# Token stage of a convolution, attention and expert kernel: a root moved on Pool, gather indices computed a chunk ahead, sums by quarter, and another semaphore ahead of the router

## The chip, the cores and the metric

The kernel runs on one core of a Trainium2 chip. The metric is the device time of one execution in microseconds (us). Five engines take part, each with its own instruction stream, and they meet only at semaphores: PE (TensorE, matmuls and transposes), DVE (VectorE), ACT (ScalarE), POOL (GpSimd) and SP (SyncE, which here does nothing but issue DMAs). Pool issues DMAs too, those with a list of row indices (indirect DMAs).

## The reference, cut to what matters

Four images of 256 channels and 64x64 pixels pass a deformable convolution with batch norm and a relu, then an attention block over windows of 64 tokens, then a mixture of experts, in which each token goes to two of eight experts:

```python
logits = tokens @ router_w.T
probs = softmax(logits)
rw, re = top_k(probs, 2)
rw = rw / maximum(rw.sum(-1), 1e-12)
combine = zeros((N, 8)).at[arange(N)[:, None], re].set(rw)
out = tokens
for e in range(8):
    h = gelu(tokens @ w1[e] + b1[e])
    y = h @ w2[e] + b2[e]
    out = out + combine[:, e:e + 1] * y
```

The attention block has a layer norm ahead of it (called the first norm below) and one behind it, ahead of the router (the second norm). Everything is float32.

## The kernel before, in words

**Two stages.** The convolution stage takes the first 1790 us and is not touched. The token stage (`token_stage`) follows. It cuts the 4 x 4096 tokens into 32 chunks of 512, so 8 chunks to an image, and a chunk into 4 quarters of 128 tokens. There are three kinds of work: attention with the routing of a chunk (`att`), the expert matmuls on tiles of 128 gathered tokens (`exp`, 72 tiles to an image, 9 to a step), and the combination (`com`), which gathers the two expert results of each token and adds them, weighted, to the token. Experts of an image can begin only when all its chunks are routed, and the combination only when its experts are done. So step i (0 to 49) works on attention of chunk i, on expert tiles of step m = i - 9 and on the combination of chunk c = i - 18, as far as there are such. What runs in which steps:

| steps | work | trace, us |
|---|---|---|
| 0 to 8 (A) | attention only | 1790 to 2223.5 |
| 9 to 17 (B) | attention, experts | to 2710.8 |
| 18 to 31 (C) | attention, experts, combination | to 3458.7 |
| 32 to 40 (D) | experts, combination | to 3764 |
| 41 to 49 (E) | combination only, 9 chunks | to 3903.6 |

**What sets the order.** Each engine has a function `step(i)` in which its instructions are written out by hand; nothing is reordered later. `slot(0)` to `slot(8)` are the places between the pieces of attention at which an engine does its part of an expert tile. `j`, `i` and `par` name the chunk and the half of a double buffer.

**Pool** in a step: `add_x` (the two inputs of chunk i + 2 added, L1136), the eight gathers of the combination (`got<-results,cidx`, L1183, two for each quarter), `add_bo` (the output bias added to the kept input, L1160), then `inverse_root(1, i)` (the second norm's root, a power of -0.5, L1155), `first` (the token plus what the attention added, L1198, behind the second norm `ctok`), `inverse_root(0, i + 2)` (the first norm's root for two chunks ahead, L1155 too), and the scatter of the routed tokens to their experts' rows (`slots<-ctok,scat_idx`, L1143). Steps 8, 16 and 24 begin an image (`new_image`); there the scatter stands earlier.

**DVE** in a step: for the combination the four operations of the gather's index `cidx` (L1623 to L1633), first of all; `rmax` of the router's logits; the softmax of the scores in two halves, each with a `divide` behind ACT's exponential (L1262): the total (L1553), its inverse, and the product `prob<-prob,inverse` (L1555); `route`, which picks the two experts; behind slot 4 the eight sums of the combination (L1658 the first expert's row of each quarter, then L1662 the second's); `res<-ga,res` (L1562), the statistics of both norms, the norm `ctok` (L1489); `places`, which works out the row of each token at its experts (L1383 to L1403) and ends in `scat_idx`, whose last instruction raises `placed`.

**PE** ends a step with the router's matmul, `pf<-wr,tok_t` (L1915, 16 small matmuls). It waits for `tok_t` (the turned tokens, copied by ACT, L1345), and for `placed`, since both `places` and the router's logits live in the same tile of PSUM, `pf`: `places` reads the counts in columns 0 to 71, the logits go to columns from 128. The scores, the matmuls behind which the softmax stands, come next on PE.

**SP** issues for every expert tile the load of its tokens (L1068) and of its weights (L1069) and the store of a result 8 tiles back (L1075), and for a combined chunk the load of its base (`acc<-firsts`, L1104) and two stores of the output (L1084, L1085). The base is loaded when PE has turned the chunk before it.

The buffers `acc` and `got` are single: both hold one chunk. `cidx` has two columns, taken by `par`.

Of the kernel before, what the change touches and what calls it, by code (L numbers as in the profile page):

```python
# [20 lines left out]
ALU = mybir.AluOpType  # L21
ACT = mybir.ActivationFunctionType
AX_X = mybir.AxisListType.X

P = 128
# [10 lines left out]
IMG_CHUNKS = N // CHUNK  # L36
# [8 lines left out]
E = 8  # L45
HG = 4
PAIRS = HEADS // 2
TOP_K = 2
# [685 lines left out]
def token_stage(nc, x, conv, d, out, keep):  # L734
# [34 lines left out]
    with ExitStack() as ctx:  # L769
# [6 lines left out]
        def sem(name):  # L776
            return ctx.enter_context(nc.semaphore(name))
# [153 lines left out]
        comb_ready = sem("comb_ready")  # L931

        ranked = sem("ranked")
        place_order = sem("place_order")
        placed = sem("placed")
        scattered = [sem(f"scattered{i}") for i in range(2)]
# [41 lines left out]
        def has_input(i):  # L978

            return i + 2 < STEPS  # L980
# [143 lines left out]
        def _(pool):  # L1124
# [31 lines left out]

            def add_bo(j, par):
                pool.wait_ge(n1_ready, j + 1)
                for u in range(SUBS):
                    last = pool.tensor_tensor(res[:, par, u, :], xt[:, u, :], bo[:, :], ALU.add)  # L1160
                last.then_inc(bo_added, 1)
# [10 lines left out]
            def step(i, par):  # L1172
                att, exp, com, m, c = stages(i)
                new_image = starts_image(i)
                if att and has_input(i):
                    add_x(i + 2, par)
                if com:
                    if starts_image(c):
                        all_results(c // IMG_CHUNKS + 1)
                    pool.wait_ge(cidx_ready, c + 1)  # L1180
                    for u in range(SUBS):
                        for k in range(TOP_K):
                            pool.indirect_dma_start(got[:, k, u, :], None, results[c // IMG_CHUNKS % KEPT],  # L1183
                                                    bass.IndirectOffsetOnAxis(cidx[:, par, k * SUBS + u:k * SUBS + u + 1], 0))\
                                .then_inc(got_in[u], 16)
                if att and has_front(i):
                    add_bo(i + 1, 1 - par)
                if new_image and has_routes(i):
                    scatter(i - 1, 1 - par)
                    pool.wait_ge(padded, i // IMG_CHUNKS)  # L1190
                    for e in range(E):
                        pool.indirect_dma_start(slots, bass.IndirectOffsetOnAxis(pad_idx[:, e:e + 1], 0),
                                                zero[:, :], None).then_inc(pads_out, 16)
                if att:
                    inverse_root(1, i)
                    pool.wait_ge(n2_ready, i + 1)
                    at_least(pool, first_out, i * 16)
                    pool.tensor_tensor(first[:, :], res[:, par, :, :].rearrange("p u c -> p (u c)"),  # L1198
                                       tok[:, par, :, :].rearrange("p u c -> p (u c)"), ALU.add)\
                        .then_inc(first_ready, 1)  # L1200
                    if has_input(i):
                        inverse_root(0, i + 2)
                    if not new_image:
                        scatter(i - 1, 1 - par)

# [150 lines left out]
        def _(dve):  # L1356
# [13 lines left out]
            def places(i, par, img):  # L1370
# [12 lines left out]
                dve.wait_ge(ranked, i + 1)  # L1383
                before_ = pf[:, 0:SUBS * E].rearrange("p (u e) -> p u e", e=E)
                chained(dve.tensor_tensor(place[:, :, :], before_, over_u(filled[:, :]), ALU.add))
                dve.tensor_tensor(filled[:, :], filled[:, :], pf[:, 64:64 + E], ALU.add)
                chained(dve.tensor_tensor(place[:, :, :], place[:, :, :], over_u(region[:, img % 2, :]), ALU.add))  # L1387
                chained(dve.tensor_tensor(place[:, :, :], place[:, :, :], sel[:, :, :], ALU.mult))
                dve.tensor_reduce(high[:, :], place[:, :, :], AX_X, ALU.max)
# [167 lines left out]
            def second_norm(i, par):  # L1557
# [4 lines left out]
                backed(i, dve.tensor_tensor(flat, ga_all, flat, ALU.add))  # L1562
                norm_stats(1, i, res[:, par, :, :], backed)

            def routed_on(i, ins):
                ins.then_inc(route_order, 1)
                dve.wait_ge(route_order, rorder.next(i))
# [35 lines left out]
            def step(i, par):  # L1603
# [12 lines left out]
                    if exp:  # L1616
                        expert_slot(m, t, m % 2, who)

                if com:
                    which, image = c, c // IMG_CHUNKS  # L1620

                    mine = (P, TOP_K * SUBS, E)
                    ins = dve.tensor_tensor(region_of[:, :, :], row_hist[:, which, :].unsqueeze(2).broadcast_to(mine),  # L1623
                                            region[:, image % 2, :].unsqueeze(1).broadcast_to(mine), ALU.is_ge)
                    ins.then_inc(cidx_order, 1)
                    dve.wait_ge(cidx_order, 3 * c + 1)
                    dve.tensor_tensor(region_of[:, :, :], region_of[:, :, :],
                                      shrink[:, image % KEPT, :].unsqueeze(1).broadcast_to(mine), ALU.mult)\
                       .then_inc(cidx_order, 1)
                    dve.wait_ge(cidx_order, 3 * c + 2)  # L1630
                    dve.tensor_reduce(shift_by[:, :], region_of[:, :, :], AX_X, ALU.add).then_inc(cidx_order, 1)
                    dve.wait_ge(cidx_order, 3 * c + 3)
                    dve.tensor_tensor(cidx[:, par, :], row_hist[:, which, :], shift_by[:, :], ALU.subtract)\  # L1633
                       .then_inc(cidx_ready, 1)
                if routes:
                    take_logits(i - 1)
                if att:
# [13 lines left out]
                if routes:  # L1651
                    route(i - 1)
                slot(4)
                if com:
                    dve.wait_ge(acc_in, (c + 1) * 16)
                    for u in range(SUBS):
                        dve.wait_ge(got_in[u], (c + 1) * 32)
                        dve.scalar_tensor_tensor(acc[:, u, :], got[:, 0, u, :], gate_hist[:, c, u:u + 1], acc[:, u, :],  # L1658
                                                 ALU.mult, ALU.add).then_inc(acc_half, 1)
                    for u in range(SUBS):  # L1660
                        dve.wait_ge(acc_half, c * SUBS + u + 1)
                        dve.scalar_tensor_tensor(acc[:, u, :], got[:, 1, u, :], gate_hist[:, c, SUBS + u:SUBS + u + 1],  # L1662
                                                 acc[:, u, :], ALU.mult, ALU.add).then_inc(acc_done, 1)
                if routes and new_image:
                    places(i - 1, 1 - par, (i - 1) // IMG_CHUNKS)
                if front:
# [29 lines left out]
        def _(pe):  # L1696
# [115 lines left out]
            def step(i, par):  # L1812
# [15 lines left out]
                def turn_out(v):  # L1828
                    pe.wait_ge(acc_done, c * SUBS + 2 * v + 2)
                    at_least(pe, out_kept, c * 2 + v)  # L1830
                    if routes:

                        pe.wait_ge(placed if new_image else route_in, i)
                    for h in range(HALVES):
                        for u in (2 * v, 2 * v + 1):
                            at = h * 256 + (u % 2) * P
                            last = turn(pf[:, at:at + P], acc[:, u, h * P:(h + 1) * P])
                    last.then_inc(out_turned, 1)
# [68 lines left out]
                if att:  # L1907
# [1 line left out]
                    if com:  # L1909
                        pe.wait_ge(out_kept, (c + 1) * 2)  # L1910
                    if routes:
                        pe.wait_ge(placed, i)
                    for u in range(SUBS):
                        for h in range(HALVES):
                            last = pe.matmul(pf[:, 128 + u * E:128 + (u + 1) * E], tok_t[:, h, u * P:(u + 1) * P],  # L1915
# [113 lines left out]
```

## Time and profile before

| | us |
|---|---|
| median of three runs | 3906.96 |
| lowest and highest of them | 3903.76, 3908.46 |
| the profiled execution | 3905.79 |
| its span in the trace | 3903.6 |
| busy in the span: PE, DVE, POOL, ACT | 3257.7, 2898.1, 1988.5, 1733.2 |

How the rows further down are read. A line of the timeline gives the start (us from the span's start), the length (us), engine, line, operation, the tile written and those read with their shapes, "xN" where N instructions stand together, and in brackets how long the engine sat idle before it and what ended that. A line of the table by stretches gives the stretch, its length, then for PE, weight loads, DVE, ACT and POOL busy time and instructions, the granted clock of TensorE (1.00 is 2.4 GHz, 0.50 is 1.2 GHz), the share of the DMA engines and the GB/s that they moved. A line of the chain gives start, length and the instruction. SPq is SP's own queue: the time in which it issues a DMA.

### The profile page before, as it was taken

How to read it: one execution, taken by the hardware profiler on the slowest of the kernel's cores; microseconds unless marked ns; L12 is line 12 of the kernel's file. 1: busy time of each engine (PE TensorE's matmuls, PEld its weight loads, DVE VectorE, ACT ScalarE, POOL GpSimd, SP SyncE). 2: the span in 40 equal slices, each digit the busy share in tenths (PEclk: the TensorE clock that was granted, in tenths of full speed). 3: DMA queues.
4: the chain of work that ended last, by engine and by line, in shares of the span. 5: the costliest groups of instructions: out<-in, count | busy, mean ns of one | idle time of the engine just before them, and what ended most of it. 6: DMA issues, size and time to landing. Idle time of an engine off the chain costs nothing.

```text
span 3903.6 us, 70706 instructions
## 1 busy us (share of the span) xinstructions
PE 3257.7 (83%) x21394; PEld 2522.8 (65%) x21394; DVE 2898.1 (74%) x7338; ACT 1733.2 (44%) x3521; POOL 1988.5 (51%) x1974
## 2 busy tenths in 40 slices
PE   5899889998999888876777699998999899967741
PEld 2667667766777666654555577776777677756631
DVE  3988998999898999974777677766777687752222
ACT  2555555554555555542333244443445344433310
POOL 2666666666666766752333433334444544442234
PEclk9999999999999999997888799998999899989975
DMA  6999999999999999972111244435555555557754
GB/s 227 401 410 411 391 392 411 411 401 374 411 411 406 407 402 400 404 298 91 55 55 55 94 145 139 143 122 158 179 176 178 166 183 163 168 162 224 232 177 135
DMA packets 454653, 992.02 MB, mean 254 GB/s; under 512 B 76340, under 2 KB 253940, under 8 KB 453128
## 3 DMA queue, kind: packets, MB, share of 16 engines
q0 software_dynamic: 192000, 675.39, 44.7%
q1 hardware_dynamic: 262280, 312.11, 25.3%
q8 instruction: 179, 2.93, 0.3%
q14 instruction: 194, 1.59, 0.1%
HBM read 825.79 MB, written 161.52 MB: 253 GB/s over the span
## 4 chain that ended last, share of the span: by engine, by line
PE 21%; DVE 15%; issue 5%; ACT 4%; POOL 4%; SPq 3%; DMA 2%; ACTq 0%; DVEq 0%; POOLq 0%
PE ga L1777 3%; PE ph L1715 3%; PE fa L1767 3%; PE py L1724 3%; PE ga L1884 3%; PE pf L1915 2%; DVE ln_stats L1478 2%; POOL got L1183 2%; PE ga L1871 1%; DVE prob L1555 1%; DMA results<-ys 1%; DVE place L1387 1%; PE fa L1698 1%; DVE prob L1548 1%; DVE top L1547 1%
## 5 line engine op out<-in xcount | busy, mean ns | idle before, releaser
L351 POOL DMA_INDIRECT rows<-table,idx_all x1152 | 1100.9, 956 | 596.5 <-DVE mixed_sb L523 350.3
L684 PE MATMUL ps_conv<-sampled,weights 128*128 128x256 f32 x4608 | 1092.7, 380 | 0.0
L523 DVE SCALAR_TENSOR_TENSOR ps_acc<-rows,wts_all,ps_acc 128x256 f32<-128x256 f32 x2304 | 955.4, 481 | 137.3 <-ACT ps_acc L379 112.0
L684 PEld LDWEIGHTS ps_conv<-sampled,weights 128*128 128x128 f32 x4608 | 832.8, 191 | 89.7
L379 ACT ACTIVATE ps_acc<-rows,wts_all 128x256 f32<-128x256 f32 x1152 | 534.4, 476 | 620.4 <-DMA rows<-table,idx_all 440.1
L671 PE MATMUL ps_turn<-ident,mixed_sb 128*128 128x128 f32 x2304 | 370.3, 283 | 153.2 <-DVE mixed_sb L523 140.5
L523 DVE SCALAR_TENSOR_TENSOR mixed_sb<-rows,wts_all,ps_acc 128x256 f32<-128x256 f32 x1152 | 497.9, 473 | 0.0
L671 PEld LDWEIGHTS ps_turn<-ident,mixed_sb 128*128 128x128 f32 x2304 | 253.3, 141 | 345.6 <-DVE mixed_sb L523 298.3
L1155 POOL TENSOR_TENSOR ln_rs<-ln_var,c_power 128x4 f32<-128x4 f32 x64 | 65.8, 1028 | 692.2 <-DVE ln_var L1484 692.1
L1183 POOL DMA_INDIRECT got<-results,cidx x256 | 252.4, 986 | 294.2 <-DVE cidx L1633 223.0
L1724 PE MATMUL py<-w,hid_t 128*128 x1152 | 314.2, 396 | 95.5 <-DVE ys L1367 51.2
L386 ACT ACTIVATE sampled<-ps_turn 128x512 f32<-128x512 f32 x576 | 335.0, 582 | 121.3 <-PE ps_turn L671 120.7
L1143 POOL DMA_INDIRECT slots<-ctok,scat_idx x256 | 264.5, 1033 | 166.6 <-DVE scat_idx L1403 98.2
L1367 DVE TENSOR_TENSOR ys<-py,b 128x256 f32<-128x256 f32 x288 | 121.4, 422 | 304.6 <-PE py L1724 156.5
L1715 PE MATMUL ph<-xs_t,w 128*128 128x128 f32 x2304 | 318.5, 283 | 33.0 <-ACT hid_t L1233 33.0
L1715 PEld LDWEIGHTS ph<-xs_t,w 128*128 128x128 f32 x2304 | 291.1, 198 | 42.2 <-issue 42.1
L1724 PEld LDWEIGHTS py<-w,hid_t 128*128 128x128 f32 x1152 | 202.4, 196 | 126.6 <-issue 109.9
L1233 ACT ACTIVATE hid_t<-ph,b 128x128 f32<-128x128 f32 x576 | 180.3, 363 | 175.3 <-PE ph L1715 153.1
L1749 PE MATMUL fa<-nrm_t,wqk 128*128 128x512 f32 x512 | 235.5, 603 | 25.2 <-ACT qt L1250 14.2
L1225 ACT ACTIVATE xs_t<-pt 128x256 f32<-128x256 f32 x288 | 110.3, 383 | 181.1 <-PE pt L1698 180.4
L1749 PEld LDWEIGHTS fa<-nrm_t,wqk 128*128 128x128 f32 x512 | 96.6, 192 | 130.2 <-issue 93.8
L1777 PE MATMUL ga<-kdiag,qt 128*64 128x256 f32 x1024 | 170.5, 487 | 0.8 <-DVE prob L1548 0.8
(187 smaller groups left out, 4434.6 us busy)
## 6 DMA issues: line engine op xcount, KB each, us to landing
w<-in_w SPq DMA_DIRECT2D x288, 256.0 KB, 3.3
xs<-slots SPq DMA_DIRECT2D x288, 128.0 KB, 2.1
results<-ys SPq DMA_DIRECT2D x288, 128.0 KB, 3.1
table<-tok SPq DMA_DIRECT2D x68, 512.0 KB, 8.7
rows<-table,idx_all POOLq DMA_INDIRECT x1152, 11.6
raw<-in_x SPq DMA_DIRECT2D x8, 2048.0 KB, 11.1
conv_raw<-conv_sb SPq DMA_DIRECT2D x32, 512.0 KB, 7.8
firsts<-first SPq DMA_DIRECT2D x32, 512.0 KB
```

The lines of the kernel that those rows point to most:

```text
L351: pool.indirect_dma_start(rows[:, g % RING, :], None, tables[b], bass.IndirectOffsetOnAxis(idx_all[:, par, r, j, q, t:t + 1], 0))\
L379: act.activation(ps_acc[:, g % (2 * ACCS), :], rows[:, g % RING, 0:C], ACT.Copy, scale=wts_all[:, par, r, j, q, t, 0:1]).then_inc(scaled, 1)
L386: act.activation(sampled[:, pair % FILES, :, :].rearrange("p h n -> p (h n)"), ps_turn[:, pair % TURNS, :], ACT.Copy).then_inc(filed, 1)
L523: ins = dve.scalar_tensor_tensor(mixed_sb[:, g % (2 * MIX), :] if corner == CORNERS - 1 else ps_acc[:, g % (2 * ACCS), :], rows[:, g % RIN ...
L671: last = pe.matmul(ps_turn[:, pair % TURNS, at:at + P], mixed_sb[:, g % (2 * MIX), h * P:(h + 1) * P], ident[:, :], is_transpose=True, sta ...
L684: last = pe.matmul(ps_conv[:, s % 2, m, :], weights[:, t, h, m * P:(m + 1) * P], sampled[:, pair % FILES, h, :], start=(t == 0 and h == 0 ...
L1143: pool.indirect_dma_start(slots, bass.IndirectOffsetOnAxis(scat_idx[:, par, k, u:u + 1], 0), tok[:, par, u, :], None).then_inc(scattered[p ...
L1183: pool.indirect_dma_start(got[:, k, u, :], None, results[c // IMG_CHUNKS % KEPT], bass.IndirectOffsetOnAxis(cidx[:, par, k * SUBS + u:k * ...
L1715: last = pe.matmul(ph[:, f * P:(f + 1) * P], w1[:, r, h, f * P:(f + 1) * P], xs_t[:, (par + t + 1) % 2, h, :], start=(h == 0), stop=(h == ...
L1724: last = pe.matmul(py[:, 0:C], hid_t[:, (par + t) % 2, f, :], w2[:, f, e, :], start=(f == 0), stop=(f == HALVES - 1))
L1749: last = pe.matmul(fa[:, n, :], wqk[:, h, cols], nrm_t[:, h, :], start=(h == 0), stop=(h == HALVES - 1))
L1777: last = pe.matmul(ga[64 * side:64 * side + 64, u % 2, g * 256:g * 256 + 256], qt[:, g, cols], kdiag[:, g, :, cols], start=True, stop=True)
```

## The change

There are five edits, all in the token stage.

1. Pool's `inverse_root(0, i + 2)` stands directly behind `inverse_root(1, i)`, ahead of the wait for the second norm and of `first`.
2. `add_bo` waits, in addition, for `first` of two chunks back (Pool's own).
3. The four operations of the index are a function, `combine_index`, and DVE runs them behind slot 4, ahead of the sums, for the next chunk; in step 18, the first with a combination, for chunk 0 and chunk 1. Pool's gathers of a quarter wait for the sums of that quarter of the chunk before (`acc_done`).
4. The eight sums are interleaved by quarter.
5. The router's matmul on PE, and the turning of the output in steps that begin an image, wait for a new semaphore, `ranks_read`, which the second operation of `places` raises, instead of `placed`, which the last one raises.

```diff
             def add_bo(j, par):
                 pool.wait_ge(n1_ready, j + 1)
+                at_least(pool, first_ready, j - 1)
...
                     for u in range(SUBS):
+                        at_least(pool, acc_done, (c - 1) * SUBS + u + 1)
                         for k in range(TOP_K):
                             pool.indirect_dma_start(got[:, k, u, :], None, results[c // IMG_CHUNKS % KEPT],
-                                                    bass.IndirectOffsetOnAxis(cidx[:, par, k * SUBS + u:k * SUBS + u + 1], 0))\
+                                                    bass.IndirectOffsetOnAxis(cidx[:, c % 2, k * SUBS + u:k * SUBS + u + 1], 0))\
...
                 if att:
                     inverse_root(1, i)
+                    if has_input(i):
+                        inverse_root(0, i + 2)
                     pool.wait_ge(n2_ready, i + 1)
...
-                    if has_input(i):
-                        inverse_root(0, i + 2)
...
                 chained(dve.tensor_tensor(place[:, :, :], before_, over_u(filled[:, :]), ALU.add))
-                dve.tensor_tensor(filled[:, :], filled[:, :], pf[:, 64:64 + E], ALU.add)
+                dve.tensor_tensor(filled[:, :], filled[:, :], pf[:, 64:64 + E], ALU.add).then_inc(ranks_read, 1)
...
                 slot(4)
+                if com and c == 0:
+                    combine_index(0)
+                if com and c + 1 < STEPS:
+                    combine_index(c + 1)
                 if com:
                     dve.wait_ge(acc_in, (c + 1) * 16)
...
-                        pe.wait_ge(placed if new_image else route_in, i)
+                        pe.wait_ge(ranks_read if new_image else route_in, i)
...
                     if routes:
-                        pe.wait_ge(placed, i)
+                        pe.wait_ge(ranks_read, i)
```

`combine_index(c)` holds the same four operations that stood at the head of a step, with `cidx[:, c % 2, :]` as their target.

Pool, one step of stage C with a scatter at its end, in the kernel before (what stands in brackets is what the instruction waits for; `var_ready1` belongs to the first norm and `var_ready2` to the second):

```order
L1136 TENSOR_TENSOR xl<-xl,yl 128x1024 [waits relued]
L1183 DMA got<-results,cidx 128x256 [waits cidx_ready]
L1183 DMA got<-results,cidx 128x256 x7
L1160 TENSOR_TENSOR res<-xt,bo 128x256 [waits n1_ready]
L1160 TENSOR_TENSOR res<-xt,bo 128x256 x3
L1155 TENSOR_TENSOR ln_rs<-ln_var,c_power 128x4 [waits var_ready2]
L1198 TENSOR_TENSOR first<-res,ctok 128x1024 [waits first_out,n2_ready]
L1155 TENSOR_TENSOR ln_rs<-ln_var,c_power 128x4 [waits var_ready1]
L1143 DMA slots<-ctok,scat_idx 67584x256 [waits placed]
```

The same step in the changed kernel, from the gathers on:

```order
L1186 DMA got<-results,cidx 128x256 [waits acc_done,cidx_ready]
L1186 DMA got<-results,cidx 128x256
L1186 DMA got<-results,cidx 128x256 [waits acc_done]
L1186 DMA got<-results,cidx 128x256
L1162 TENSOR_TENSOR res<-xt,bo 128x256 [waits first_ready,n1_ready]
L1162 TENSOR_TENSOR res<-xt,bo 128x256 x3
L1156 TENSOR_TENSOR ln_rs<-ln_var,c_power 128x4 [waits var_ready2]
L1156 TENSOR_TENSOR ln_rs<-ln_var,c_power 128x4 [waits var_ready1]
L1203 TENSOR_TENSOR first<-res,ctok 128x1024 [waits first_out,n2_ready]
L1144 DMA slots<-ctok,scat_idx 67584x256 [waits placed]
```

The gathers now have a wait for each quarter (here the last two quarters are shown), and both roots stand ahead of `first`.

DVE behind slot 4 of a step in stage C, before:

```order
L1367 TENSOR_TENSOR ys<-py,b 128x256
L1658 SCALAR_TENSOR_TENSOR acc<-got,gate_hist,acc 128x256 [waits got_in0,acc_in]
L1658 SCALAR_TENSOR_TENSOR acc<-got,gate_hist,acc 128x256 [waits got_in1]
L1658 SCALAR_TENSOR_TENSOR acc<-got,gate_hist,acc 128x256 [waits got_in2]
L1658 SCALAR_TENSOR_TENSOR acc<-got,gate_hist,acc 128x256 [waits got_in3]
L1662 SCALAR_TENSOR_TENSOR acc<-got,gate_hist,acc 128x256 [waits acc_half] x4
L1515 TENSOR_TENSOR vdiag<-fa,bv 64x16x32 [waits v_ready]
```

And in the changed kernel:

```order
L1370 TENSOR_TENSOR ys<-py,b 128x256
L1572 TENSOR_TENSOR region_of<-row_hist,region 128x64
L1576 TENSOR_TENSOR region_of<-region_of,shrink 128x64 [waits cidx_order]
L1580 TENSOR_REDUCE shift_by<-region_of 128x8 [waits cidx_order]
L1582 TENSOR_TENSOR cidx<-row_hist,shift_by 128x8 [waits cidx_order]
L1666 SCALAR_TENSOR_TENSOR acc<-got,gate_hist,acc 128x256 [waits got_in0,acc_in]
L1666 SCALAR_TENSOR_TENSOR acc<-got,gate_hist,acc 128x256 [waits got_in1]
L1671 SCALAR_TENSOR_TENSOR acc<-got,gate_hist,acc 128x256 [waits acc_half]
L1666 SCALAR_TENSOR_TENSOR acc<-got,gate_hist,acc 128x256 [waits got_in2]
L1671 SCALAR_TENSOR_TENSOR acc<-got,gate_hist,acc 128x256 [waits acc_half]
L1666 SCALAR_TENSOR_TENSOR acc<-got,gate_hist,acc 128x256 [waits got_in3]
L1671 SCALAR_TENSOR_TENSOR acc<-got,gate_hist,acc 128x256 [waits acc_half] x2
```

The four operations of the index came from the head of the step to a place ahead of the sums, and a quarter's second sum follows soon behind its first. PE's order is the same as before; only the semaphore of the router's matmul is another one.

## Rows read from the trace of the kernel before

**Rows 1.** Table by stretches, stages D and E:

```profile
3458.70:3764.00 305.30, 211.51 (x1254) 179.70 (x1254) 84.55 (x274) 92.85 (x266) 92.13 (x96) 0.92 0.68 208
3764.00:3903.60 139.60, 19.81 (x72) 12.87 (x72) 37.97 (x106) 10.75 (x18) 68.59 (x72) 0.50 0.46 140
```

**Rows 2.** Timeline, end of step 2 (stage A):

```profile
1929.82 1.02 ACT L1345 ACTIVATE tok_t<-ga 128x1024 f32<-128x1024 f32 x1 [6.91 <-PE ga L1698]
...
1932.37 3.55 PE L1915 MATMUL pf<-wr,tok_t 128*128 128x8 f32 x16 [2.58 <-DVE scat_idx L1403]
```

**Rows 3.** Timeline, end of step 21 and step 22 (stage C):

```profile
2916.03 1.38 DVE L1489 TENSOR_SCALAR ctok<-res,ln_mv,ln_rs 128x256 f32<-128x256 f32 x4
...
2919.82 1.01 POOL L1155 TENSOR_TENSOR ln_rs<-ln_var,c_power 128x4 f32<-128x4 f32 x1
2919.94 0.19 DVE L1388 TENSOR_TENSOR place<-place,sel 128x32 f32<-128x32 f32 x1
...
2922.04 2.07 PE L1915 MATMUL pf<-wr,tok_t 128*128 128x8 f32 x16 [1.50 <-DVE scat_idx L1403]
...
2932.51 1.04 ACT L1262 ACTIVATE prob<-prob 128x1024 f32<-128x1024 f32 x1
2932.85 2.38 POOL L1136 TENSOR_TENSOR xl<-xl,yl 128x1024 f32<-128x1024 f32 x1
...
2935.13 1.23 DVE L1555 TENSOR_TENSOR prob<-prob,inverse 128x1024 f32<-128x1024 f32 x1
...
2961.81 1.22 DVE L1562 TENSOR_TENSOR res<-ga,res 128x1024 f32<-128x1024 f32 x1 [1.49 <-PE ga L1884]
```

**Rows 4.** Timeline, end of step 10 and step 11 (stage B):

```profile
2327.57 1.92 PE L1915 MATMUL pf<-wr,tok_t 128*128 128x8 f32 x16
...
2336.42 1.04 ACT L1262 ACTIVATE prob<-prob 128x1024 f32<-128x1024 f32 x1
...
2338.03 2.37 POOL L1136 TENSOR_TENSOR xl<-xl,yl 128x1024 f32<-128x1024 f32 x1
...
2339.04 2.48 DVE L1555 TENSOR_TENSOR prob<-prob,inverse 128x1024 f32<-128x1024 f32 x1
```

**Rows 5.** Table by stretches, the scores behind those two routers:

```profile
2329.50:2331.50 2.00, 2.00 (x17) 1.29 (x18) 1.12 (x4) 0.00 (x0) 1.47 (x2) 1.00 0.76 267
2924.10:2927.40 3.30, 3.30 (x17) 1.84 (x16) 1.35 (x5) 0.00 (x0) 2.39 (x4) 0.55 0.47 168
```

**Rows 6.** What the router's line waited for: us in all, times:

```profile
  DVE scat_idx L1403: 43.1, 25
```

**Rows 7.** Timeline, two chunks of stage E:

```profile
3809.37 0.94 POOL L1183 DMA_INDIRECT got<-results,cidx  x1 [4.97 <-DVE cidx L1633]
...
3818.13 0.95 POOL L1183 DMA_INDIRECT got<-results,cidx  x1 [0.30 <-issue]
...
3820.89 0.48 DVE L1658 SCALAR_TENSOR_TENSOR acc<-got,gate_hist,acc 128x256 f32<-128x256 f32 x1 [1.94 <-DMA got<-results,cidx]
...
3822.88 0.22 DVE L1623 TENSOR_TENSOR region_of<-row_hist,region 128x64 f32<-128x64 f32 x1
...
3824.08 0.95 POOL L1183 DMA_INDIRECT got<-results,cidx  x1 [5.00 <-DVE cidx L1633]
```

**Rows 8.** DMA issues: count, KB each, median us from issue to landing:

```profile
acc<-firsts SPq DMA_DIRECT2D x32, 512.0 KB, 4.6
```

**Rows 9.** Chain of the token stage, the last gather's DMA:

```profile
3892.34 2.68 DMA got<-results,cidx
```

**Rows 10.** Timeline, SP's queue in stage D:

```profile
3606.38 0.47 SPq L1075 DMA_DIRECT2D results<-ys  x1
...
3609.29 0.47 SPq L1075 DMA_DIRECT2D results<-ys  x1
...
3616.57 2.29 SPq L1085 DMA_DIRECT2D out<-final  x1
```

**Rows 11.** Waits of SP's queue from 3530 to 3764: us, times, longest:

```profile
SPq L1075 <- DVE ys L1367: 16.7, 13, 3.2
```

More of the change, by code:

```diff
@@ L933, in token_stage @@
         ranked = sem("ranked")
+        ranks_read = sem("ranks_read")
         place_order = sem("place_order")
@@ L1563, in second_norm, with combine_index @@
                 norm_stats(1, i, res[:, par, :, :], backed)
+            def combine_index(c):
+                which, image = c, c // IMG_CHUNKS
+                mine = (P, TOP_K * SUBS, E)
+                ins = dve.tensor_tensor(region_of[:, :, :], row_hist[:, which, :].unsqueeze(2).broadcast_to(mine),
+                                        region[:, image % 2, :].unsqueeze(1).broadcast_to(mine), ALU.is_ge)
+                ins.then_inc(cidx_order, 1)
+                dve.wait_ge(cidx_order, 3 * c + 1)
+                dve.tensor_tensor(region_of[:, :, :], region_of[:, :, :],
+                                  shrink[:, image % KEPT, :].unsqueeze(1).broadcast_to(mine), ALU.mult)\
+                   .then_inc(cidx_order, 1)
+                dve.wait_ge(cidx_order, 3 * c + 2)
+                dve.tensor_reduce(shift_by[:, :], region_of[:, :, :], AX_X, ALU.add).then_inc(cidx_order, 1)
+                dve.wait_ge(cidx_order, 3 * c + 3)
+                dve.tensor_tensor(cidx[:, c % 2, :], row_hist[:, which, :], shift_by[:, :], ALU.subtract)\
+                   .then_inc(cidx_ready, 1)
             def routed_on(i, ins):
@@ L1617, in slot @@
                         expert_slot(m, t, m % 2, who)
[L1619 to L1634, printed above, removed]
                 if routes:
@@ L1653, in step @@
                 slot(4)
+                if com and c == 0:
+                    combine_index(0)
+                if com and c + 1 < STEPS:
+                    combine_index(c + 1)
                 if com:
                     dve.wait_ge(acc_in, (c + 1) * 16)
[L1656 to L1663, printed above, removed]
+                    for u in range(SUBS + 1):
+                        if u < SUBS:
+                            dve.wait_ge(got_in[u], (c + 1) * 32)
+                            dve.scalar_tensor_tensor(acc[:, u, :], got[:, 0, u, :], gate_hist[:, c, u:u + 1],
+                                                     acc[:, u, :], ALU.mult, ALU.add).then_inc(acc_half, 1)
+                        if u > 0:
+                            v = u - 1
+                            dve.wait_ge(acc_half, c * SUBS + v + 1)
+                            dve.scalar_tensor_tensor(acc[:, v, :], got[:, 1, v, :],
+                                                     gate_hist[:, c, SUBS + v:SUBS + v + 1],
+                                                     acc[:, v, :], ALU.mult, ALU.add).then_inc(acc_done, 1)
                 if routes and new_image:
```

## The prediction

> **What bounds the kernel now.** I read the table by stretches first. It separates the stages, and they have different limits, so one figure for the whole kernel would mislead. Edits 1 and 5 act in stages A to C. Edits 3 and 4 act from step 18 on and matter most in E. In E no engine is busy for even half of the time: POOL for 68.59 of 139.60 us, DVE for 37.97, PE for 19.81 [rows 1]. That is a loop of waits, and the timeline names it. Pool stands 4.97 and 5.00 us idle ahead of the first gather of a chunk, and what ends it is the index, which DVE makes behind the sums of the chunk before. From one chunk's first gather to the next are 3824.08 - 3809.37 = 14.71 us [rows 7].
>
> For A to C I went to the wait ahead of the router. Of 28 router matmuls that wait for `placed` (32 less those of steps 0, 8, 16 and 24), 25 show idle time that the last operation of `places` ends, 43.1 us in all [rows 6]. In A the other input, `tok_t`, is ready at 1929.82 + 1.02 = 1930.84, and the matmul starts at 1932.37, so the gate costs at most 1.53 us [rows 2]. In C PE has been idle for 1.50 us [rows 3].
>
> **Edit 5, the router's gate.** The new semaphore rises on the second operation of `places`. The fourth, L1388, starts at 2919.94, while PE ran out of other work at 2922.04 - 1.50 = 2920.54 [rows 3]. So the new gate is open when PE arrives, and the router starts 1.50 us earlier. What comes of that is decided behind it, and two things can change it.
>
> The first is the clock. Where the router followed 1.50 us of idle time, its scores ran at a granted clock of 0.55, near the 1.2 GHz level. Where PE came to the router without idle time, they ran at 1.00, 2.4 GHz [rows 5]. From the router's start to the end of the first exponential are 2932.51 + 1.04 - 2922.04 = 11.51 us in the first case [rows 3] and 2336.42 + 1.04 - 2327.57 = 9.89 us in the second [rows 4]. Without the idle time I expect the second.
>
> The second is Pool's `add_x`. It hangs on `placed`, behind the scatter, and doesn't move. The product L1555 takes 1.23 us when it starts clear of it [rows 3], and 2.48 us when it starts inside it [rows 4]. In C, 1.50 + 1.62 = 3.12 us earlier puts L1555 at 2932.01, ahead of `add_x` at 2932.85, and the whole 3.12 is kept. With the clock still low, 1.50 earlier is 2933.63, inside `add_x` (2932.85 to 2935.23). It would be held until about 2935.23, where it starts now (2935.13), and nothing is gained [rows 3].
>
> - Stage A, 7 gates: between 0 and 1.48 each (1.53 less the 0.05 that step 0, without a gate, takes behind `tok_t`). PE has no expert work beside it and runs low either way (the router takes 3.55 us here [rows 2] and 1.92 in B [rows 4]), so nothing comes on top, and `add_x` may take a part as in C: I take about half, 0.8: 5.6 us.
> - Stage B, 8 gates: three are free already, as that at 2327.57, which shows no idle time [rows 4]. Each of the other five is worth 1.50 plus 2.48 - 1.23 = 1.25 by leaving `add_x`: 2.75 x 5 = 14 us. Bounds: 0 and 22 (all eight).
> - Stage C, 12 gates (14 steps less step 24, and less the last, behind which no attention comes): between 0 and 3.12. I take 3.0, by the warm row, since expert tiles fill PE right up to the router: 36 us.
>
> Sum of the gates: 55.6 us, bounds 0 and 70.
>
> **Edits 3 and 4 in E.** With an index a chunk ahead, Pool's next gather no longer waits for a chunk's last sum, only for the sums of its own quarter, which are long done. Pool then issues without a break: (3818.13 - 3809.37) / 7 = 1.25 us a gather, 10.0 us a chunk [rows 7]. A second loop must not be longer: base load 4.6 us to landing [rows 8], eight sums that at 0.48 each take at most 3.8 [rows 7], and PE's turn until the next load can be issued. I put it at 10 to 10.5 and take a period of 10.3. Before, the last chunk's gathers begin at 3809.37 + 5 x 14.71 = 3882.9, and the last gather's DMA starts at 3892.34 [rows 9], 11.3 us ahead of the end of the span. After, the gathers of chunk 23, which now open E, are issued in D already. Those of chunk 24 start when chunk 23's base has landed and its first quarter is summed, 3764.0 + 4.6 + 1.3 = about 3770. Seven periods later, at 3842, the last chunk begins. Its last gather's DMA starts some 8.8 later, at 3851 [rows 7], and 10 us later is the end (11.3 less 1.3, since with sums by quarter only one quarter is left behind the last landing): 3861 instead of 3904. **Gain 43 us**, bounds 6 (only the index's own 3824.08 - 3822.88 = 1.20 for some five chunks) and 45 (a period of 10.0).
>
> **Edits 3 and 4 in C and D.** In C the index, at most 1.20 us [rows 7], now stands ahead of the sums, where DVE later has 1.49 us of idle time ahead of L1562 [rows 3]. That hides it; without that cover it would cost up to 1.20 x 12 = 14 us. Step 24, where the places stand there too, has no such cover: -1 us. Step 18 loses. It makes index 0 behind slot 4 instead of at its head, and the sums wait for the gathers: 0.9 for the index, 0.4 to the first issue, 8.8 to the last, 2.76 for its landing (3820.89 - 3818.13), some 1 for what is left of the sums [rows 7]; less the 3.3 that the sums took and 1.49 of idle time [rows 3] that is **-9.5 us**, bounds -12 and -6. D is set by SP, which issues a tile's DMAs in some 2.9 us (3609.29 - 3606.38) [rows 10] and waits for only 16.7 us in all [rows 11]. Earlier gathers don't shorten that: 0, bounds -5 and +5.
>
> **Edits 1 and 2.** The first norm's root takes 1.01 us [rows 3] and is not waited for where it stood, so making it earlier gains nothing. In its new place it runs beside `ctok` (1.38 us) [rows 3], which is on the path to `tok_t`. The nearest rows say that this is free: the root at 2919.82 ran beside L1388, which reads two tiles of SBUF and took 0.19 us unheld [rows 3]. The other end is that `ctok` waits for the whole root, 1.0 x 30 steps = 30 us. I take 0, from the row. Pool reaches `first` not before `ctok` ends, so nothing queued behind it (`first`, the scatter) moves. The wait in `add_bo` is for Pool's own work of two chunks back: 0.
>
> The Trainium skill, page "SBUF — State Buffer", section "SBUF: two separate sides", says that VectorE and GpSimd share a pair of ports which one instruction locks for its whole length, while the other blocks. By it `ctok` could be held for most of the root, and the sum would be up to 30 us lower. Row 2919.94 doesn't bear that out for a root this small, though the 2.48 beside `add_x` [rows 4] agrees with it for a large operation.
>
> **Sum:** 55.6 + 43 - 9.5 - 1 = 88 us off the profiled execution's 3905.8, which is 1 us below the median of the runs: **3818 us**.
>
> **Rivals.**
> - The clock stays at its low level behind the router. Then C's 36 us are lost in `add_x`, as worked out above: 19.6 + 43 - 10.5 = 52 off, **3854**. For it: the clock was 0.55 there, and 1.00 is shown for another stage. Against it: the idle time ahead of the router is the one thing that differs in the two rows.
> - The root holds `ctok`: 30 us come back, **3848**. For it: the held product of rows 4, and both engines run at once in every step. Against it: row 2919.94.
> - The second loop of E takes 12 instead of 10.3 (the turn waits for ACT twice): 12 us come back, **3830**.
> - Slower. Gathers that run ahead in D lie beside SP's issuing, and SP's issues are held: one output store took 2.29 us instead of about 0.5 [rows 10]. D has some 72 tiles with both; 1.8 us for each is 130 us, **3948**. It decides from (88 + 8) / 72 = 1.3 us a tile. Against it: most stores beside gathers took 0.47.
>
> **How the numbers follow.** Chances: forecast 0.62, low clock 0.17, held norm 0.10, longer loop 0.07, held issues 0.04. A change under 0.2% (8 us) can't be told from none. The first four all end far below that; between them and the last 0.02 is left for no difference: faster 0.94, same 0.02, slower 0.04. The range takes in the first four cases: from 3796 (gates 69, tail 45, step 18 at -6 and D at +2, 110 off) to 3858 (the low clock, with 4 us more for the index).
>
> **What would show it.** In the changed profile the router's matmul should have no idle time ended by `scat_idx`; the scores behind it should run at a clock near 1.00 in C; L1555's counterpart should start ahead of `add_x` there; steps of C should last some 3 us less. Gathers in E should stand 10 to 10.5 us a chunk, with only the issue between them, and step 18 should be some 10 us longer. `ctok` at 1.38 clears the root; at 2.4 it convicts it. I am wrong most easily in C, where 36 us hang on the clock.

## The result and the profile after

The changed kernel takes 3879.65 us (median of four runs, 3876.5 to 3884.43) against 3907.71 us of the kernel before, a ratio of 0.9927 with a 95% interval of 0.9915 to 0.9939. That is 28 us less; forecast were 88 us less, 3818, with a range up to 3858. The forecast was right that it gets faster and too high by a factor of three.

Where the 60 us are missing is read by stages. The profiled executions (spans 3903.6 and 3876.0) are cut at the start of the router's matmul of steps 0, 8, 17 and 31:

| stretch | before | after | change | forecast |
|---|---|---|---|---|
| to step 0 (nothing edited there) | 1840.4 | 1842.9 | +2.5 | 0 |
| A, step 0 to 8 | 383.1 | 383.7 | +0.6 | -5.6 |
| B, step 8 to 17 | 487.3 | 489.2 | +1.9 | -14 |
| C, step 17 to 31 | 747.9 | 761.5 | +13.6 | -25.5 |
| D and E, step 31 to the end | 444.9 | 398.7 | -46.2 | -43 |

So the end gave what it should in sum, and the router's gate gave nothing: 55.6 us were forecast for it in A, B and C. The +13.6 of C are steps 18 and 24 (12.3 us, see the last part of the account below); the other twelve steps together stayed within 1.5 us of what they were.

The gate itself opened as forecast. This is the end of step 21 and step 22 in the timeline of the changed kernel, the place of [rows 3]:

```profile
2938.11 1.85 PE L1925 MATMUL pf<-wr,tok_t 128*128 128x8 f32 x16
...
2947.05 1.04 ACT L1265 ACTIVATE prob<-prob 128x1024 f32<-128x1024 f32 x1
...
2949.66 3.88 DVE L1558 TENSOR_TENSOR prob<-prob,inverse 128x1024 f32<-128x1024 f32 x1
2950.09 2.36 POOL L1137 TENSOR_TENSOR xl<-xl,yl 128x1024 f32<-128x1024 f32 x1
...
2957.31 1.09 PE L1708 MATMUL ga<-ident,prob 128*128 128x128 f32 x8 [1.50 <-DVE prob L1551]
...
2960.70 2.04 PE L1725 MATMUL ph<-xs_t,w 128*128 128x128 f32 x8 [1.53 <-ACT hid_t L1236]
```

The router has no idle time ahead of it any more. The exponential ends 2947.05 + 1.04 - 2938.11 = 9.98 us behind its start (9.89 forecast; 11.51 before). And the product L1558 starts ahead of `add_x`, by 0.43 us where 0.84 were worked out. But it takes 3.88 us, not 1.23: it ends 1.09 us behind the end of `add_x` (2952.45), although it began first. Then PE waits twice for about 1.5 us. The first of these waits, for the softmax on DVE, is new in this step; the second, for ACT, was there before with 1.00 us. The low clock went with the idle time. This is the table by stretches of the changed kernel, the scores behind the router and the expert matmuls behind the new wait (the granted clock is the third number from the end):

```profile
2939.90:2941.90 2.00, 2.00 (x18) 1.30 (x18) 1.97 (x8) 0.00 (x0) 1.67 (x2) 1.00 0.81 254
2960.60:2964.00 3.40, 3.30 (x13) 3.05 (x14) 0.54 (x1) 1.82 (x5) 2.77 (x5) 0.55 0.36 92
```

The scores run at the high level now, and the matmuls behind the new idle time run near the low one, 0.55, as the scores did in [rows 5]. The waits of PE over the whole of C say the same (us in total, times, longest), first in the kernel before, then in the changed one:

```profile
PE pf L1915 <- DVE scat_idx L1403: 19.0, 14, 1.5
PE ph L1715 <- ACT hid_t L1233: 15.2, 14, 1.3
...
PE ga L1698 <- DVE prob L1548: 4.9, 1, 4.9
```

```profile
PE ph L1725 <- ACT hid_t L1236: 19.4, 14, 1.5
PE ga L1708 <- DVE prob L1551: 19.2, 11, 4.3
```

19.0 us of waiting for `places` have gone; 14.3 more of waiting for the softmax on DVE and 4.2 more of waiting for ACT have come. (Step 18 adds one wait of 10.6 us for `vdiag`, which stands behind the sums on DVE; that is the loss which the forecast had for this step.) The norm `ctok`, 1.38 us in [rows 3], is what it was (here the shortest, median and longest of one of its four instructions, in ns), so the root in its new place does not hold it:

```profile
L1492 DVE TENSOR_SCALAR ctok<-res,ln_mv,ln_rs x128: 404/408/415, 1838.3 to 3472.8; 128x256 f32<-128x256 f32 x128
```

In E the gathers of two chunks, the timeline that answers to [rows 7]:

```profile
3801.09 0.95 POOL L1186 DMA_INDIRECT got<-results,cidx  x1 [1.29 <-DVE acc L1671]
...
3810.07 0.95 POOL L1186 DMA_INDIRECT got<-results,cidx  x1 [0.30 <-issue]
3810.47 0.48 DVE L1666 SCALAR_TENSOR_TENSOR acc<-got,gate_hist,acc 128x256 f32<-128x256 f32 x1 [1.54 <-DMA got<-results,cidx]
3810.87 0.48 DVE L1671 SCALAR_TENSOR_TENSOR acc<-got,gate_hist,acc 128x256 f32<-128x256 f32 x1
...
3812.10 0.95 POOL L1186 DMA_INDIRECT got<-results,cidx  x1 [1.08 <-DVE acc L1671]
```

The period is 3812.10 - 3801.09 = 11.0 us instead of 14.7. Pool still waits 1.08 us, now for the first quarter's second sum, which stands behind the second quarter's first sum (3810.47), and that one waits for its gather.

### The profile page after: what moved, and what is told of

The parts are those of the page before. It is cut to its first block, busy times and chain, and to the rows that moved or that the text cites. A ratio compares the mean times of both kernels' runs of the same rounds, so it can differ in the third digit from the quotient of the medians.

```text
span 3876.0 us, 70767 instructions
## 1 busy us (share of the span) xinstructions
PE 3257.6 (84%) x21394; PEld 2529.5 (65%) x21394; DVE 2945.1 (76%) x7338; ACT 1733.6 (45%) x3521; POOL 1993.4 (51%) x1974
## 4 chain that ended last, share of the span: by engine, by line
PE 23%; DVE 13%; issue 5%; ACT 4%; POOL 3%; DMA 3%; SPq 2%; ACTq 0%; DVEq 0%; POOLq 0%
PE ph L1725 4%; PE py L1734 3%; PE fa L1777 3%; DVE prob L1558 3%; PE ga L1894 2%; PE ga L1787 2%; PE ga L1708 2%; PE pf L1925 2%; PE ga L1881 2%; DVE ln_stats L1481 1%; DMA got<-results,cidx 1%; POOL slots L1144 1%; DVE prob L1551 1%; DVE top L1550 1%; DVE total L1556 1%
## 5 line engine op out<-in xcount | busy, mean ns | idle before, releaser
L1734 PE MATMUL py<-w,hid_t 128*128 x1152 | 323.7, 406 | 83.7 <-DVE ys L1370 40.9
L1725 PE MATMUL ph<-xs_t,w 128*128 128x128 f32 x2304 | 329.9, 289 | 38.6 <-ACT hid_t L1236 38.5
L1725 PEld LDWEIGHTS ph<-xs_t,w 128*128 128x128 f32 x2304 | 301.5, 204 | 48.7 <-issue 48.5
L650 PE MATMUL ps_off<-padded,woff 128*32 128x512 f32 x1152 | 149.4, 613 | 5.9 <-DVE padded L463 5.9
```

The source lines that it names most:

```text
L1725: last = pe.matmul(ph[:, f * P:(f + 1) * P], w1[:, r, h, f * P:(f + 1) * P], xs_t[:, (par + t + 1) % 2, h, :], start=(h == 0), stop=(h == ...
L1734: last = pe.matmul(py[:, 0:C], hid_t[:, (par + t) % 2, f, :], w2[:, f, e, :], start=(f == 0), stop=(f == HALVES - 1))
```

## The experiments

The theory from the trace, "held product": the product can't end until 1.1 us after `add_x`, whichever of them begins first, and this eats what the gate gives. Rivals: PE is the bound of these steps anyway; or the index ahead of the sums and the root in its new place eat the gain. All kernels below stand on the changed kernel unless it is said otherwise, and were timed in five rounds beside runs of the kernel before, whose median was 3908 to 3909 in each set.

**late_add.** Pool's `add_x` waits for the product.

```diff
                 if att and has_input(i):
+                    pool.wait_ge(probs_ready, 2 * i + 1)
                     add_x(i + 2, par)
```

> The changed kernel, with one wait more: Pool starts add_x of a step only when DVE has finished the product (L1558) of that step's first half. Theory 'held product': in the changed kernel the product takes 3.88 us instead of 1.23, since add_x starts 0.4 us behind it and holds it; this has eaten what the router's gate gave. Then the product is back at 1.23 here, steps of stage C last some 50.5 to 51.5 us instead of 53, and the kernel takes 3820 to 3840 us, some 40 to 60 less than the changed one. Rival 'PE is full': PE has no idle time ahead of the router now, and the steps couldn't be shorter whatever DVE does. Then the product is short here too, but the time is within 8 us of the changed kernel's 3880. Rival 'index and root on DVE': as the second, within 8 us.

Measured: 3819.99 us (3816.24 to 3824.87), ratio 0.9778 (0.9765 to 0.9790). The product and `add_x` now stand one behind the other:

```profile
2809.25 1.22 DVE L1559 TENSOR_TENSOR prob<-prob,inverse 128x1024 f32<-128x1024 f32 x1
2810.56 2.36 POOL L1137 TENSOR_TENSOR xl<-xl,yl 128x1024 f32<-128x1024 f32 x1 [0.92 <-DVE prob L1559]
```

The steps of C without 18 and 24 take 49.7 us on average, before 52.1, in the changed kernel 52.2. PE is not the bound at 52, and the index and the root, which are untouched here, did not eat the gain. Both rivals fall, at least as the main cause.

**gate_back.** Edit 5 alone undone.

```diff
-                        pe.wait_ge(ranks_read if new_image else route_in, i)
+                        pe.wait_ge(placed if new_image else route_in, i)
...
-                        pe.wait_ge(ranks_read, i)
+                        pe.wait_ge(placed, i)
```

> The changed kernel with edit 5 alone undone: the router's matmul waits for placed again. Theory 'held product': what the shorter gate gave is lost in the product, so undoing it costs nothing: 3870 to 3888 us, the product at 1.23 in C, with 1.5 us of idle time on PE and the low clock at the scores again. The prediction's step (the gate is worth 55 us): 3935 us. Rival 'index and root on DVE' (the gate's gain is there and other edits eat it): 3920 to 3935.

Measured: 3876.53 us (3871.26 to 3880.42). In the changed kernel the shorter gate is worth nothing. With it undone the product starts just as `add_x` ends, here in step 20, and takes 1.23 us again:

```profile
2830.56 1.92 PE L1925 MATMUL pf<-wr,tok_t 128*128 128x8 f32 x16 [1.51 <-DVE scat_idx L1406]
...
2841.22 2.39 POOL L1137 TENSOR_TENSOR xl<-xl,yl 128x1024 f32<-128x1024 f32 x1
2843.65 1.23 DVE L1558 TENSOR_TENSOR prob<-prob,inverse 128x1024 f32<-128x1024 f32 x1
```

**root_back.** Edit 1 alone undone.

```diff
                     inverse_root(1, i)
-                    if has_input(i):
-                        inverse_root(0, i + 2)
...
                         .then_inc(first_ready, 1)
+                    if has_input(i):
+                        inverse_root(0, i + 2)
```

> The changed kernel with edit 1 alone undone: the first norm's root stands behind first again. Theory 'held product': the root in its new place holds nothing (ctok takes 1.38 us there as before), so the time is within 6 us of 3880. Rival 'root holds the norm': some 20 to 30 us less, 3850 to 3860.

Measured: 3883.95 us (3877.29 to 3886.0), ratio 0.9932 (0.9919 to 0.9944). The intervals of the two ratios overlap: the root's place is worth nothing that this can tell.

**split_add.** `add_x` as two operations, one for each half.

```diff
-                pool.tensor_tensor(xl[:, par, :, :], xl[:, par, :, :], yl[:, par, :, :], ALU.add).then_inc(summed, 1)
+                for h in range(HALVES):
+                    last = pool.tensor_tensor(xl[:, par, h, :], xl[:, par, h, :], yl[:, par, h, :], ALU.add)
+                last.then_inc(summed, 1)
```

> The changed kernel with add_x as two operations of half the size, one behind the other. If what holds the product is one Pool instruction at a time, and the product gets through between the two, it takes some 2.4 to 2.7 us instead of 3.88 and the kernel gains about 1.2 us in some 20 steps, 3850 to 3865 us. If Pool's second operation follows without a break for DVE, the product stays at 3.9 and the time within 6 us of 3880. By 'PE is full' the time is within 8 us of 3880 either way.

Measured: 3892.91 us (3879.11 to 3897.09). That is 13 us above the changed kernel and 7 above what was expected for this case; where these come from was not followed up (in the profiled execution about half of the difference lies in stage B). The product does not get through between the two:

```profile
2963.56 4.02 DVE L1560 TENSOR_TENSOR prob<-prob,inverse 128x1024 f32<-128x1024 f32 x1
2963.99 2.50 POOL L1138 TENSOR_TENSOR xl<-xl,yl 128x512 f32<-128x512 f32 x2
```

**late_gate_back.** late_add and gate_back at once, the fourth corner of a square.

> Both at once: add_x waits for the product (as in late_add), and the router waits for placed again (as in gate_back). With the product never held, the gate's worth can be read by itself, against late_add's 3820 us. Theory 'held product': the gate is worth something only where the product is free, so this one lies 35 to 50 us above late_add, at 3855 to 3870, a little below gate_back's 3877 because of the few products that were held there. Rival 'the wait alone': the later add_x helps by something else on Pool, whatever the gate: 3820 to 3830.

Measured: 3894.52 us (3894.02 to 3896.84). The square of medians:

| | router waits for `placed` | router waits for `ranks_read` |
|---|---|---|
| `add_x` at once | 3876.5 | 3879.7 |
| `add_x` behind the product | 3894.5 | 3820.0 |

The gate is worth nothing in the first row and 74.5 us in the second. My expectation missed by some 25 us in the corner: the wait has a price of its own, 18 us with the old gate. By the trace it pushes the gathers and with them `add_bo` back, onto DVE's `route`. Pool's `add_bo` and one of the operations that it holds:

```profile
2974.27 3.21 POOL L1162 TENSOR_TENSOR res<-xt,bo 128x256 f32<-128x256 f32 x4
...
2975.15 0.89 DVE L1610 TENSOR_TENSOR same<-rprob 128x256 f32<-128x256 f32 x1
```

This operation takes 0.42 us when it is alone. In C 11 of its 14 take over 0.6 us here and in late_add, and none does in the kernel before, in the changed kernel or in gate_back.

**late_index18.** late_add, with index 0 at the head of step 18 again.

```diff
+                if com and c == 0:
+                    combine_index(0)
                 if routes:
                     take_logits(i - 1)
...
-                if com and c == 0:
-                    combine_index(0)
```

> late_add, with index 0 made at the head of step 18 again, as in the kernel before, so that the first gathers don't start at slot 4. Step 18 took 62.0 us in late_add and 53.6 in the kernel before. If the two indices and the late gathers are what makes it long: step 18 at some 51 to 53 us, the kernel at 3809 to 3813. If not, 3820.

Measured: 3805.05 us (3801.41 to 3811.31), 4 us better than expected. Step 18 takes 49.7 us instead of 62.0.

**late_pairs.** late_index18, with both sums of a quarter side by side.

```diff
-                    for u in range(SUBS + 1):
-                        if u < SUBS:
-                            dve.wait_ge(got_in[u], (c + 1) * 32)
...
-                        if u > 0:
-                            v = u - 1
-                            dve.wait_ge(acc_half, c * SUBS + v + 1)
...
+                    for u in range(SUBS):
+                        dve.wait_ge(got_in[u], (c + 1) * 32)
...
+                        dve.wait_ge(acc_half, c * SUBS + u + 1)
...
```

> late_index18, with both sums of a quarter side by side (first, second, first, second) instead of the second behind the first of the next quarter. In stage E of the changed kernel Pool waits 1.1 us a chunk for the first quarter's second sum, which stands behind the next quarter's gather; the period is 11.0 us. If that wait goes: period 10.0 us, 6 to 8 us off late_index18, 3802 to 3806. If the load of the base holds the loop instead: no change.

Measured: 3802.36 us (3801.11 to 3805.0). The period in E falls from 11.0 to some 10.2 us (in five of the seven chunks; the other two take 10.9 and 11.8), and D and E together from 400.7 to 394.6 us in the profiled executions, but C is longer by 6.4 in this one. In the medians only 2.7 us are left, less than such a comparison can tell.

**late_two_ahead.** late_pairs, with the index two chunks ahead, behind the sums.

```diff
                 if com and c == 0:
                     combine_index(0)
+                    combine_index(1)
...
-                if com and c + 1 < STEPS:
-                    combine_index(c + 1)
...
+                if com and c + 2 < STEPS:
+                    combine_index(c + 2)
```

> late_pairs, with the index made two chunks ahead, behind the sums instead of ahead of them (indices 0 and 1 at the head of step 18). Tells what the index ahead of the sums costs. If it is hidden, as the idle time of DVE in C says (0.6 to 1.2 us ahead of L1565): within 4 us of late_pairs, and step 24 some 1 us shorter. If it lies on the path: 10 to 14 us less.

Measured: 3803.11 us (3801.75 to 3808.49): no difference. The index ahead of the sums is hidden.

**gate_only.** The kernel before with edit 5 alone.

> The kernel before with edit 5 alone. Theory 'held product': PE's idle time ahead of the router goes and the scores run at the high clock, the product starts ahead of or inside add_x and takes 2.5 to 3.9 us, and the time stays within 8 us of the kernel before, 3900 to 3916. The prediction's step: 55 us less, 3852.

Measured: 3894.12 us (3887.71 to 3901.51), ratio 0.9968 (0.9957 to 0.9979). This lies 6 us outside what I expected. The product is held, 3.4 to 3.7 us in most steps of C, and still C is 15 us shorter than before (732.5 against 747.9), B 5 shorter and A 3 longer. So the gate alone keeps some 15 of its forecast 36 us in C, and none in the changed kernel. Two steps, 26 and 27, show why in part: there `add_x` starts 2.1 us behind the product, the product takes 1.23 us, and the steps take 49.5 us each, against 51.7 before and 52.9 and 52.6 in the changed kernel. What in edits 1, 3 and 4 takes the 15 us is not settled; undone one at a time on their own, the root is worth nothing and the index, with `add_x` late, nothing either.

**late_bo.** late_pairs, with `add_bo` moved to where DVE works from PSUM.

```diff
                 if att and has_front(i):
+                    if has_routes(i):
+                        pool.wait_ge(comb_ready, i)
+                    if com:
+                        pool.wait_ge(acc_done, (c + 1) * SUBS)
                     add_bo(i + 1, 1 - par)
```

> late_pairs, with add_bo moved as well: it waits for the end of route and, where there is a combination, for the chunk's sums, and so runs beside DVE's vdiag, which reads PSUM and one tile of SBUF. In the late kernels add_bo lies on route's operations (same<-rprob 0.89 us instead of 0.42). Theory 'held by Pool, whichever starts first': these are back at 0.42, DVE has some 2 us less in a step of C, PE's wait for vdiag shrinks, and the kernel takes 3785 to 3798 us. Rival: add_bo holds vdiag in their place, or PE is full: 3799 to 3806.

Measured: 3780.14 us (3778.57 to 3781.41), ratio 0.9672 (0.9659 to 0.9686), the fastest of all and better than I expected. `add_bo` runs beside `vdiag`, which isn't held; `route` is free (that Pool wins whichever starts first, as the expectation says, is more than the traces show, see the last section):

```profile
2948.76 0.42 DVE L1614 TENSOR_TENSOR same<-rprob 128x256 f32<-128x256 f32 x1
...
2957.21 2.59 DVE L1523 TENSOR_TENSOR vdiag<-fa,bv 64x512 f32<-64x512 f32 x4
2957.43 2.77 POOL L1162 TENSOR_TENSOR res<-xt,bo 128x256 f32<-128x256 f32 x4 [9.13 <-issue]
```

Steps of C take 48.6 us, 3.5 less than before.

## Why the prediction was wrong

**The step that failed.** "In C, 1.50 + 1.62 = 3.12 us earlier puts L1555 at 2932.01, ahead of `add_x` at 2932.85, and the whole 3.12 is kept." The way up to the product came true within half a microsecond: no wait, the high clock, the product ahead of `add_x`. The last clause did not: a product that begins 0.43 us ahead is held all the same, for 3.88 us instead of 1.23. C's 36 us hung on that, and so did B's 14 and A's 5.6, since there too the earlier product came to lie on `add_x` or went deeper into it (in B 3.6 to 3.9 us in seven of eight steps, before 1.2 to 2.5).

Two smaller things went with it. `add_x` was to stay where it was, and it came 10.16 us behind the first issue of its scatter (2939.93 in the changed kernel) instead of 10.67 (2922.18), because one of those issues had taken 1.69 us before and none takes more than 1.17 now. Less 0.17 us by which the scatter itself began later, that is most of the missing 0.41 us of lead. And B's 1.25 us for each gate by "leaving `add_x`" was read at 2327.57, a gate that was free already: of the five gates in B that showed idle time, only one had a product of 2.48 us behind it, and the other four had 1.22 to 1.63.

late_add shows the step from the other side. With the collision taken away the kernel takes 3820 us: A is 9.1 us shorter than in the kernel before (5.6 forecast for its gates), B 15.7 (14), and the twelve steps of C without 18 and 24 are 29 us shorter (36). That 3820 lies so near to the forecast of 3818 is partly luck, since late_add also pays for its own wait, as the square shows.

The row to see it was there. In [rows 3] the product began at 2935.13, 0.10 ahead of the end of `add_x`, and ended at 2936.36, 1.13 behind it. The product stood against the end of `add_x` already (in six of the ten steps of C with a gate ahead and an `add_x` in them it began at most 0.14 us ahead of that end), so an earlier start there could only move it into `add_x`, unless it came far enough ahead. I read 1.23 us as "free"; a start earlier by 1 us would have been "held".

A second row stood between two lines of [rows 3], and it concerns the gate itself. The third operation of `places` lies inside Pool's `first`:

```profile
2917.49 2.36 POOL L1198 TENSOR_TENSOR first<-res,ctok 128x1024 f32<-128x1024 f32 x1 [2.89 <-DVE ctok L1489]
...
2917.96 1.94 DVE L1387 TENSOR_TENSOR place<-place,region 128x32 f32<-128x32 f32 x1
```

L1387 takes 0.18 us in four steps and 1.94 or more in 26 of the 32. So the 1.50 us that the router waited for `placed` are less than the 1.76 us that this operation, ahead of `placed`, loses beside `first`. That the wait comes from there is read from the trace alone: no run here moves `first` away.

**The port rule.** The Trainium skill, page "SBUF — State Buffer", section "SBUF: two separate sides", was weighed for the small root, where [rows 3] spoke against it, and `ctok` in the changed kernel and root_back agree with the rows. The place where its lock mattered was the product. That the loser blocks for the whole of the other's instruction agrees with 3.88 us here. That the one which starts first gets the ports does not agree with the starts in these traces at a lead of 0.43 us: the product started first and was the loser. At a lead of 0.8 us it does agree (the last section has the rows). The measurement decides.

**The rivals.** The low clock at 3854 had the right consequence, that C's gain is lost in `add_x`, by a cause that did not occur: the scores ran at 1.00. The low clock moved behind the new wait. That the root holds the norm did not happen (`ctok` 408 ns against 407). The slower case, held issues in D, did not happen either: D got shorter, 28.9 us a chunk against 30.1 (chunks 15 to 22, from first sum to first sum), where I had put 0.

**The end.** Forecast 43 us for D and E, measured 46.2: 8 of them in D between the first sums of chunks 15 and 22, for which I had none, and 37 from chunk 22 to the end. That the sum came out is luck: E gave less than forecast and D made up for it. Why D got shorter was not followed up. In E the period was 11.0 us instead of 10.3 (11.2 in the mean of seven), because of the first quarter's second sum behind the next quarter's gather. late_pairs, which undoes that order, has the 10.2.

**Step 18 and step 24.** Step 18 lost 8.5 us (62.1 against 53.6; -9.5 forecast, though the terms as written add up to 9.1). late_index18 gave 15 us back by the medians, 12 of them in step 18, more than the whole of it. Step 24 lost 3.8 us (72.6 against 68.8) where 1 was forecast; the index and the held product of that step both lie ahead of its places, and late_add, which frees the product, takes 70.1.

**The index in C** was put at nothing; late_two_ahead agrees. **Edit 2** shows no wait: `add_bo` waits once, 1.2 us for DVE, in the changed kernel as in the kernel before.

## What to carry to other kernels

When a step is made earlier, look at what runs on the neighbouring engine at the new time, and don't take a start a few tenths of a microsecond ahead for the right of way: move the neighbour away with a wait on a semaphore, as late_add does, and the gain appears. An operation that begins at the very end of another engine's operation may look undisturbed and still have no room to move forward; compare its end with the other's end, step by step. A wait added for this pushes everything behind it on its engine, so check the next collision too (late_bo found 22 us there).

## What the runs showed of the hardware

A DVE product of two tiles in SBUF and a Pool sum of two tiles in SBUF don't run side by side, and the Pool sum goes first even when by the trace it starts up to 0.43 us later. Three pairs from the changed kernel's timeline, the product begun inside `add_x`, 0.11 us ahead of it, and (above) 0.43 us ahead:

```profile
1945.22 2.36 POOL L1137 TENSOR_TENSOR xl<-xl,yl 128x1024 f32<-128x1024 f32 x1
1945.76 2.94 DVE L1558 TENSOR_TENSOR prob<-prob,inverse 128x1024 f32<-128x1024 f32 x1
...
2789.66 3.56 DVE L1558 TENSOR_TENSOR prob<-prob,inverse 128x1024 f32<-128x1024 f32 x1
2789.77 2.36 POOL L1137 TENSOR_TENSOR xl<-xl,yl 128x1024 f32<-128x1024 f32 x1
```

The product ends 1.12, 1.09 and 1.09 us behind the end of `add_x`, so of its 1.23 us hardly 0.14 were done before, however early within these bounds it began. The changed kernel has 17 steps in which the product begins 0.11 to 0.44 us ahead, and it is held in all of them.

With a longer lead it is the other way round. In step 3 of the kernel before, the softmax's subtraction, also of two tiles in SBUF, begins 0.81 us ahead of `add_x`:

```profile
1941.61 1.22 DVE L1548 TENSOR_TENSOR prob<-prob,top 128x1024 f32<-128x1024 f32 x1
1942.42 2.62 POOL L1136 TENSOR_TENSOR xl<-xl,yl 128x1024 f32<-128x1024 f32 x1
```

DVE's operation keeps its 1.22 us, and Pool's takes 2.62 instead of about 2.36. This stands six times in the traces of the kernel before and of gate_back, with leads of 0.81 to 0.83 us, and `add_x` takes 2.61 to 2.64 us each time. No pair has a lead between 0.44 and 0.81, so where it turns is open, and so is why a short lead loses.

Two Pool operations one behind the other hold the product through both (4.02 us in split_add). Gathers issued by Pool at the same time did not hold it: in gate_back the product at 2843.65 took 1.23 us beside a gather begun at 2843.77. `vdiag`, which reads PSUM and one tile of SBUF, ran beside `add_bo` unheld in late_bo: all its operations take 87.5 us there and 87.4 in the kernel before.
